# Flamingo layer pair with a 64-expert stage: weights as stationary operand, two experts on the column halves

## The chip, the cores and the metric

The kernel runs on 1 core of one Trainium2 chip. The metric is the device time of one execution in microseconds (us), as a median over runs. TensorE is PE in the profile (its weight loads are PEld), VectorE is DVE, ScalarE is ACT, GpSimd is POOL, and SyncE, which only issues DMAs here, is SP.

## The reference

A tensor x of 4 x 512 tokens by 512 columns goes through two layers, each a cross attention or expert block and then a feed-forward block, with a gate `tanh(g)` on each. All but the last block is as in the kernel before and is not touched. The last block is this one, in fp32:

```python
# E, K, H, F = 64 experts, 6 per token, 512, 192;  T = 2048 tokens here;  CAP = 2 * (512 * 6 // 64) = 96
topk_w, topk_ids = _grouped_topk(x @ gate_w, bias)          # routing weights and experts of each token
buf = ...                                                   # [64, 96, 512]: the tokens of each expert, 96 slots
h = silu(einsum('ech,ehf->ecf', buf, w_gate)) * einsum('ech,ehf->ecf', buf, w_up)
out = einsum('ecf,efh->ech', h, w_down)
y = segment_sum(gathered_out * w, tok, num_segments=Tn)     # w: routing weight of a token for that expert
shared = silu(x @ ws_gate) * (x @ ws_up) @ ws_down
return y + shared
```

The routing weight w enters once per token and expert. As it is one number per row of an expert's output, it may be multiplied into h (before the down product) or into the row of the result.

## The kernel before

The kernel is written by hand, engine by engine, with a semaphore for each hand-over. Each engine carries out its own list in order. Up to about 655 us of the profile it computes the first three blocks, the router and most of the shared expert. Then comes the expert stage, which takes the 64 experts as 32 pairs (`PAIRS`, counter t; e is the expert, 2t or 2t + 1).

Weights. SP loads a pair in `load_pair` (L384): four DMAs of 384 KB (gate and up of each expert, 128 partitions x 4 x 192 fp32, L390) and one of 768 KB (both down matrices, L392). There are `PW` = 7 places for pairs in SBUF. The gate and up loads of pair t wait until the gate and up products of pair t - 7 are done (`gu6_done`), the down load until its down product is done (`y6_done`). Pairs 0 to 4 are loaded before the stage; from pair 5 on the loads are issued in it (L598), after the first eight gathers have landed.

Tokens. GpSimd gathers the 96 rows of an expert (`gather`, L811: 512 columns and 64 routing weights, one of 8 buffers `xg`) and adds the 96 rows of a finished expert to DRAM (`add`, L818: a DMA that reads, adds and writes, to `out` for even experts and `odd_sum` for odd ones, at most one of each kind in flight). Its list is add(e), gather(e + 10).

One expert on the engines:

- `turn_rows` (L1659, PE): 4 transposes of 96 x 128, with every fourth column of the gathered rows (`k:D:KD`, a step of 16 bytes) as stationary operand, into bank e % 2; ACT copies them to `bT` (L1963, `bt`).
- `gate_up6` (L1680, PE): for k in 0..3 one matmul with `bT[:, e % 2, k, :]` (128 x 96) as stationary operand and gate and up weights (128 x 384) as moving operand. The result is [96 tokens, 384] in one bank. An fp32 matmul is two records in the profile.
- ACT takes silu of the gate half (L1968); DVE multiplies it with the up half and with the routing weight (L1302, `hidden`) into `h6`.
- `turn_h6` (L1667, PE): 3 transposes of the pair's `h6` (step of 12 bytes), so that the hidden columns lie on partitions: expert 2t on partitions 0 to 63, 2t + 1 on 64 to 127. DVE copies them to `hT6` (L1309, `hidden_columns`).
- `down6` (L1697, PE): for m in 0..2 and both experts a matmul of 64 rows (stationary 64 x 96, moving 64 x 512) on the row halves of the array; DVE copies the result to `ob` (L1314, `result`), from which GpSimd adds.

PE's order is gate_up6(2t + 2), gate_up6(2t + 3), down6(t); the transposes stand between the matmuls of gate_up6, one after each k. After pair 31 comes a tail: the last adds, `odd_l` read back (L605), the shared expert of the last 512 tokens, and the last stores.

Of the kernel before, what the change touches and what calls it, by code (L numbers as in the profile page):

```python
# [18 lines left out]
D = 512  # L19
# [77 lines left out]
def build(nc, x, ids, ctx, g_xattn, g_ffn, w_gate, w_up, w_down, gamma, gate_w, bias,  # L97
# [9 lines left out]
    with ExitStack() as st:  # L107
# [358 lines left out]
        def tiles_of(a, odd):  # L466
# [6 lines left out]
        row_turned, bt_out, gu6_done, sil6_ready, h6_ready, h6_turned, ht6_out, y6_done, o_ready, merged = (  # L473
            sem(n) for n in ("row_turned", "bt_out", "gu6_done", "sil6_ready", "h6_ready", "h6_turned", "ht6_out", "y6_done",
# [28 lines left out]
        with nc.Block() as block:  # L503
            @block.sync
            def _(sp):
# [94 lines left out]
                sp.wait_ge(gu6_done, 2 * (PAIRS // PW * PW) + 2)  # L600
# [10 lines left out]
            def _(pool):  # L611
# [218 lines left out]
                for e in range(GR, GR + 2):  # L830
# [12 lines left out]
            def _(dve):  # L843
# [453 lines left out]
                def hidden(e):  # L1297
                    t = e // 2
                    dve.wait_ge(sil6_ready, e + 1)
                    if e % 2 == 0:  # L1300
                        need(dve, h6_turned, t - 1)
                    dve.scalar_tensor_tensor(out=h6[0:CAP, t % 2, e % 2, :], in0=bank(2 + e % 2)[0:CAP, F1:2 * F1],  # L1302
                                             scalar=xg[0:CAP, e % GR, D + e:D + e + 1], in1=sg[0:CAP, e % 2, :],
                                             op0=ALU.mult, op1=ALU.mult).then_inc(h6_ready, 1)

                def hidden_columns(t):
                    dve.wait_ge(h6_turned, t + 1)
                    need(dve, y6_done, t - 1)
                    dve.tensor_copy(hT6[:, t % 2].rearrange("p m c -> p (m c)"), bank(6 + t % 2)[:, 0:3 * CAP]).then_inc(ht6_out, 1)  # L1309
# [6 lines left out]
                hidden(0)  # L1316
                hidden(1)
                for r in range(KD):
                    dve.wait_ge(sh_stored[r], 16 * NS // KD)
                dve.wait_ge(sd_done, NS)  # L1320
                for t in range(PAIRS):
                    if t + 1 < PAIRS:
                        hidden(2 * t + 2)
                    hidden_columns(t)
                    if t + 1 < PAIRS:
                        hidden(2 * t + 3)
# [17 lines left out]
            def _(pe):  # L1344
# [310 lines left out]
                def turn_rows(e, k):  # L1655
                    if k == 0:
                        pe.wait_ge(g_in6[e % GR], 16 * (e // GR) + 16)
                        need(pe, bt_out, e - 1)
# [350 lines left out]
```

## Time and profile before

| | us |
|---|---|
| time before, median of 3 runs | 992.57 (989.99 to 995.22) |
| profiled execution: span | 995.4 |
| PE busy in the span | 927.2 |
| DVE, ACT, POOL busy | 630.7, 409.8, 605.1 |

The span runs from the first to the last instruction of one profiled execution; no other time of that execution is recorded. It lies 2.8 us above the median of the runs, and within 0.2 us of the slowest. The page cuts it in 40 slices of 24.9 us; the expert stage is slices 27 to 39, of which DMA is busy for 90% or more in 28 to 37. Matmuls are pipelined, so their durations overlap: the distance between starts is what one costs.

### The profile page before, as it was taken

The page shows a single profiled execution, that of the slowest core. Times are in us where ns is not written, and L with a number is a line of the kernel's source. Part 1 is how long each engine was busy: PE and PEld are TensorE (multiplying, and loading weights), DVE is VectorE, ACT ScalarE, POOL GpSimd, SP SyncE. Part 2 cuts the span into 40 slices and gives each one's busy share as a digit, 9 for nine tenths or more (in the row PEclk, how much of TensorE's full clock was granted, in tenths as well). Part 3 has the DMA queues.
Part 4 walks back from the last instruction along what each step waited for, and adds up shares of the span by engine and source line. Part 5 has one row for each costly group of instructions (what it writes and reads, how often), then busy time and mean ns, then how long its engine had stood idle before and what let it go on. Part 6 is the DMA issues. An engine that isn't in the chain of part 4 may idle for free.

```text
span 995.4 us, 13117 instructions
## 1 busy us (share of the span) xinstructions
PE 927.2 (93%) x4130; PEld 459.4 (46%) x4130; DVE 630.7 (63%) x1124; ACT 409.8 (41%) x896; POOL 605.1 (61%) x550
## 2 busy tenths in 40 slices
PE   5998999969999998999999999989999999999993
PEld 4454555423444433455454454335555555555530
DVE  5896978468988988788888878942222222222222
ACT  5664666424555534666666653321111111111100
POOL 4787787249999996887777740133455445544430
PEclk9999999999999999999999999999999999999996
DMA  8556342193343333500104049379999999999658
GB/s 285 155 192 227 116 139 95 49 168 54 57 73 58 54 53 91 212 22 23 26 28 138 1 162 327 111 242 347 337 346 347 337 340 334 336 330 335 136 87 214
DMA packets 105250, 173.75 MB, mean 175 GB/s; under 512 B 49712, under 2 KB 49856, under 8 KB 104800
## 3 DMA queue, kind: packets, MB, share of 16 engines
q1 hardware_dynamic: 88512, 129.13, 40.3%
q0 software_dynamic: 16672, 43.79, 18.1%
q8 instruction: 35, 0.57, 0.2%
q14 instruction: 31, 0.25, 0.1%
HBM read 130.72 MB, written 35.48 MB: 167 GB/s over the span
## 4 chain that ended last, share of the span: by engine, by line
PE 51%; POOL 14%; DVE 6%; issue 5%; DMA 2%; ACT 1%; DVEq 0%; POOLq 0%; ACTq 0%
PE PS L1680 17%; PE PS L1697 9%; PE PS L1492 6%; PE PS L1521 6%; PE PS L1508 5%; POOL ARENA L727 5%; POOL ARENA L720 4%; PE PS L1659 2%; PE PS L380 2%; DMA SLAB<-odd_sum 1%; DVE ARENA L1282 1%; DVE CT L1281 1%; POOL ARENA L715 1%; POOL ARENA L707 1%; PE PS L1455 1%
## 5 line engine op out<-in xcount | busy, mean ns | idle before, releaser
L779 POOL TENSOR_TENSOR ARENA<-ARENA 128x512 f32<-128x512 f32 x128 | 130.5, 1042 | 43.2 <-DVE ARENA L1094 43.2
L1455 PE MATMUL PS<-SLAB,ARENA 128*128 128x512 bf16 x512 | 116.5, 383 | 10.8 <-DVE ARENA L1021 8.2
L1968 ACT ACTIVATE ARENA<-PS 96x192 f32<-96x192 f32 x64 | 20.9, 326 | 243.2 <-PE PS L1680 243.2
L818 POOL DMA_INDIRECT out<-ARENA,idx x32 | 45.9, 1435 | 120.4 <-DVE ARENA L1314 120.4
L1875 ACT ACTIVATE ARENA<-PS,ARENA 128x512 f32<-128x512 f32 x128 | 86.5, 684 | 39.2 <-DVE ARENA L1088 39.2
L1680 PE MATMUL PS<-SLAB,ARENA 128*96 128x384 f32 x240 | 94.8, 496 | 0.0
L1302 DVE SCALAR_TENSOR_TENSOR ARENA<-PS,ARENA 96x192 f32<-96x192 f32 x64 | 26.4, 413 | 99.8 <-ACT ARENA L1968 99.8
L1455 PEld LDWEIGHTS PS<-SLAB,ARENA 128*128 128x128 bf16 x512 | 49.5, 98 | 75.2 <-issue 19.1
L1314 DVE COPY ARENA<-PS 96x512 f32<-96x512 f32 x64 | 41.1, 682 | 67.1 <-PE PS L1697 62.9
L1088 DVE TENSOR_REDUCE ARENA<-PS 128x2 f32<-128x1024 f32 x64 | 75.5, 1219 | 10.0 <-PE PS L1492 9.7
L811 POOL DMA_INDIRECT ARENA<-rows,idx x64 | 59.8, 934 | 35.1 <-DVE idx L1295 11.2
L1822 ACT ACTIVATE ARENA<-PS 128x512 f32<-128x512 f32 x64 | 38.2, 596 | 87.2 <-PE PS L1455 87.2
L720 POOL TENSOR_TENSOR ARENA<-ARENA 128x1024 f32<-128x1024 f32 x32 | 61.4, 1920 | 19.1 <-DVE ARENA L1030 18.7
L1401 PE MATMUL PS<-CT,XNT 128*128 x152 | 71.3, 613 | 1.8 <-ACT XNT L1753 1.3
L1385 PE MATMUL PS<-CT,ARENA 128*128 x152 | 68.5, 594 | 1.6 <-ACT ARENA L1743 1.6
L1659 PEld LDWEIGHTS PS<-ident,ARENA 96*128 96x128 f32 x256 | 49.9, 197 | 41.3 <-issue 25.6
L1508 PEld LDWEIGHTS PS<-ident,ARENA 128*128 128x128 f32 x512 | 54.7, 141 | 29.3 <-POOL ARENA L779 24.2
L1659 PE MATMUL PS<-ident,ARENA 96*128 96x96 f32 x256 | 66.0, 262 | 2.4 <-DMA ARENA<-rows,idx 2.4
L1476 PE MATMUL PS<-SLAB,ARENA 128*128 128x512 bf16 x256 | 59.5, 381 | 9.3 <-DMA ARENA<-ARENA 6.8
L1492 PE MATMUL PS<-ARENA 64*128 64x512 f32 x256 | 65.2, 624 | 0.9 <-DMA ARENA<-in_ctx 0.6
L1508 PE MATMUL PS<-ident,ARENA 128*128 128x128 f32 x512 | 64.7, 278 | 1.1 <-POOL ARENA L779 0.6
L1521 PE MATMUL PS<-XNT,CT 128*64 128x512 f32 x256 | 61.8, 605 | 0.8 <-ACT XNT L1884 0.8
(282 smaller groups left out, 1832.8 us busy)
## 6 DMA issues: line engine op xcount, KB each, us to landing
SLAB<-in_L_ffn_w_gate SPq DMA_DIRECT2D x30, 384.0 KB, 19.7
SLAB<-in_L_ffn_w_up SPq DMA_DIRECT2D x30, 384.0 KB, 20.4
X<-in_L_ffn_w_down SPq DMA_DIRECT2D x14, 768.0 KB, 18.7
SLAB<-in_L_ffn_w_down SPq DMA_DIRECT2D x10, 768.0 KB, 18.1
CT<-in_L_ffn_w_gate SPq DMA_DIRECT2D x16, 384.0 KB, 20.1
CT<-in_L_ffn_w_up SPq DMA_DIRECT2D x16, 384.0 KB, 20.8
X<-in_ctx SPq DMA_DIRECT2D x4, 1024.0 KB, 8.9
XNT<-in_L_ffn_w_gate SPq DMA_DIRECT2D x16, 256.0 KB, 2.7
```

The lines of the kernel that those rows point to most:

```text
L720: pool.tensor_tensor(blocks(iy[:, h, :]), blocks(inter[:, par, h, :]), spread(iinv[:, h, :]), ALU.mult).then_inc(iy_ready, 1)
L779: last = pool.tensor_tensor(prob[s % 4][:, h, :], prob[s % 4][:, h, :], rec[:, s % 4, h:h + 1].to_broadcast([P, D]), ALU.mult)
L1088: dve.tensor_reduce(nmax[:, s % 4, :], bank(2 * (s % 2), 2).rearrange("p (h d) -> p h d", h=2), AX.X, ALU.max, negate=True).then_inc(max_r ...
L1401: last = pe.matmul(bank(4 + j % 2), aT[:, j % 2, k * P:(k + 1) * P], CT[:, bass.ds(e, 1), k, :].rearrange("p a s -> p (a s)"), start=(k == ...
L1455: last = pe.matmul(bank(b), QT[:, par, k * P:(k + 1) * P], w[:, k, c * D:(c + 1) * D], start=(k == 0), stop=(k == KD - 1))
L1492: last = pe.matmul(bank(2 * (s % 2) + h), qn[rows_h, i % 2, c * P:(c + 1) * P], keys4[rows_h, i % 4, :], start=True, stop=True)
L1508: last = pe.transpose(bank(turned_bank(s, h))[:, k * P:(k + 1) * P], prob[s % 4][:, h, k * P:(k + 1) * P], ident[:, :])
L1521: last = pe.matmul(bank(VBANK)[h * DH:h * DH + DH, :], CT[:, b, k, r * P + h * DH:r * P + h * DH + DH], PT[h][i % 2][:, k, :], start=(k == ...
L1659: last = pe.transpose(bank(e % 2)[:, k * CAP:(k + 1) * CAP], xg[0:CAP, e % GR, k:D:KD], ident[0:CAP, 0:CAP])
L1680: last = pe.matmul(bank(2 + e % 2)[0:CAP, 0:2 * F1].rearrange("p (n f) -> p n f", n=2), bT[:, e % 2, k, :], gate_up_of(e)[:, :, k, :], sta ...
L1697: last = pe.matmul(bank(4 + n)[0:CAP, :], hT6[half, t % 2, m, :], down_of(t)[half, m, :], start=(m == 0), stop=(m == 2))
L1875: last = act.activation(prob[s % 4][:, h, :], bank(2 * (s % 2) + h), ACT.Exp, bias=nmax[:, s % 4, h:h + 1], accum_out=esum[:, s % 4, h:h + 1])
```

## The change

Gate and up products are turned around: the weights are the stationary operand (128 x 64, every third hidden column, `m:F1:3`, a step of 12 bytes) and the tokens `bT` (128 x 96) the moving one. The two experts of a pair write to partitions 0 to 63 and 64 to 127 of the same bank, so each uses one column half of the array. The result comes out with the hidden columns on the partitions, as `down6` wants it: the three transposes `turn_h6`, the buffer `h6` and the copy `hidden_columns` go. Gate and up have a bank each (2 and 3, or 6 and 7). silu and the product run once for a pair, on 128 x 288. The routing weight no longer enters there: ACT copies it from `xg` to a new `share` (a column for each expert) ahead of each `bt`, and `result` multiplies by it instead of copying. `turn_rows` is no longer spread between matmuls but stands ahead of `gate_up6`, eight transposes at once; four experts instead of two are turned before the first product. `bT` has 4 buffers instead of 2, gathers wait for `bt_out` alone, and GpSimd runs 12 experts ahead instead of 10.

```diff
             for n in range(2):
-                need(sp, read, 2 * (t - PW) + n + 1)
+                need(sp, read, t - PW + 1)
...
-        bT = arena(2 * KD * CAP).rearrange("p (r k c) -> p r k c", r=2, k=KD)
-        sg = arena(2 * F1).rearrange("p (r f) -> p r f", r=2)
-        h6 = arena(4 * F1).rearrange("p (r n f) -> p r n f", r=2, n=2)
+        bT = arena(4 * KD * CAP).rearrange("p (r k c) -> p r k c", r=4, k=KD)
+        sg = arena(2 * 3 * CAP).rearrange("p (r f) -> p r f", r=2)
...
+        share = arena(E1)
+        def hidden_banks(t):
+            return (bank(2), bank(3)) if t % 2 == 0 else (bank(6), bank(7))
...
                 def gather(e):
-                    need(pool, row_turned, e - GR + 1)
-                    need(pool, h6_ready, e - GR + 1)
+                    need(pool, bt_out, e - GR + 1)
...
-                    if e + GR + 2 < E1:
-                        gather(e + GR + 2)
+                    if e + GR + 4 < E1:
+                        gather(e + GR + 4)
...
+                def hidden(t):
+                    dve.wait_ge(sil6_ready, t + 1)
+                    dve.wait_ge(gu6_done, t + 1)
                     need(dve, y6_done, t - 1)
+                    dve.tensor_tensor(hT6[:, t % 2].rearrange("p m c -> p (m c)"), hidden_banks(t)[1][:, 0:3 * CAP], sg[:, t % 2, :],
+                                      ALU.mult).then_inc(h6_ready, 1)
                 def result(e):
                     dve.wait_ge(y6_done, e // 2 + 1)
+                    dve.wait_ge(bt_out, e + 1)
                     need(dve, added[e % 2], ((e - OR) // 2 + 1) * 16)
-                    dve.tensor_copy(ob[0:CAP, e % OR, :], bank(4 + e % 2)[0:CAP, :]).then_inc(o_ready, 1)
+                    dve.tensor_scalar(ob[0:CAP, e % OR, :], bank(4 + e % 2)[0:CAP, :], share[0:CAP, e:e + 1], None,
+                                      ALU.mult).then_inc(o_ready, 1)
...
+                def gate_up6(t):
+                    pe.wait_ge(bt_out, 2 * t + 2)
+                    landed, behind = ew_in[t % PW]
+                    pe.wait_ge(landed, behind + 80 * (t // PW + 1))
+                    need(pe, h6_ready, t - 1)
+                    for n, done in enumerate((gate6_done, gu6_done)):
+                        for m in range(3):
+                            for k in range(KD):
+                                for of in range(2):
+                                    half = slice(of * DH, of * DH + DH)
+                                    last = pe.matmul(hidden_banks(t)[n][half, m * CAP:(m + 1) * CAP], gate_up_of(2 * t + of)[:, n, k, m:F1:3],
+                                                     bT[:, (2 * t + of) % 4, k, :], start=(k == 0), stop=(k == KD - 1))
+                        last.then_inc(done, 1)
                 def down6(t):
-                    pe.wait_ge(ht6_out, t + 1)
+                    pe.wait_ge(h6_ready, t + 1)
...
-                gate_up6(0, 2)
-                gate_up6(1, 3)
+                for e in range(4):
+                    turn_rows(e)
+                gate_up6(0)
                 for t in range(PAIRS):
+                    if t + 2 < PAIRS:
+                        turn_rows(2 * t + 4)
+                        turn_rows(2 * t + 5)
                     if t + 1 < PAIRS:
-                        gate_up6(2 * t + 2, 2 * t + 4 if t + 2 < PAIRS else None)
-                        gate_up6(2 * t + 3, 2 * t + 5 if t + 2 < PAIRS else None, t)
+                        gate_up6(t + 1)
                     down6(t)
...
                 def bt(e):
                     act.wait_ge(row_turned, e + 1)
-                    need(act, gu6_done, e - 1)
+                    need(act, gu6_done, e // 2 - 1)
+                    act.activation(share[0:CAP, e:e + 1], xg[0:CAP, e % GR, D + e:D + e + 1], ACT.Copy)
...
+                def silu6(t):
+                    act.wait_ge(gate6_done, t + 1)
+                    need(act, h6_ready, t - 1)
+                    act.activation(sg[:, t % 2, :], hidden_banks(t)[0][:, 0:3 * CAP], ACT.Silu).then_inc(sil6_ready, 1)
+                for e in range(4):
+                    bt(e)
+                for t in range(PAIRS):
+                    silu6(t)
+                    if t + 2 < PAIRS:
+                        bt(2 * t + 4)
+                        bt(2 * t + 5)
```

## Rows read from the trace of the kernel before

**Rows 1.** Windows: stretch; PE, PEld, DVE, ACT, POOL busy; granted clock, DMA share, GB/s.

```profile
800.00:840.00 40.00, 40.00 (x171) 21.05 (x168) 11.55 (x22) 5.63 (x16) 20.19 (x17) 1.00 1.05 334
```

**Rows 2.** Timeline of PE over one pair: start us, us.

```profile
779.63 2.82 PE L1697 MATMUL PS<-XNT,ARENA 64*96 64x512 f32 x12
782.38 0.89 PE L1680 MATMUL PS<-CT,ARENA 128*96 128x384 f32 x2
...
786.04 0.25 PE L1667 MATMUL PS<-ident,ARENA 96*128 96x96 f32 x1
786.12 0.28 PE L1659 MATMUL PS<-ident,ARENA 96*128 96x96 f32 x1
...
788.76 2.82 PE L1697 MATMUL PS<-CT,ARENA 64*96 64x512 f32 x12
```

**Rows 3.** DMA, 680 to 920 us: queues (packets, MB, share of 16 engines); adds (median landing).

```profile
q1 hardware_dynamic: 18283, 59.79, 69.1%
q0 software_dynamic: 9027, 21.44, 35.9%
...
out<-ARENA,idx POOLq DMA_INDIRECT x26, 8.0
```

**Rows 4.** Timeline of SP: issue of the down weights of pairs 5 and 31.

```profile
672.75 0.43 SPq L392 DMA_DIRECT2D CT<-in_L_ffn_w_down  x1
...
907.33 1.95 SPq L392 DMA_DIRECT2D X<-in_L_ffn_w_down  x1
```

**Rows 5.** Landing of those two: size, us from issue to landing.

```profile
CT<-in_L_ffn_w_down SPq DMA_DIRECT2D x1, 768.0 KB, 9.8
X<-in_L_ffn_w_down SPq DMA_DIRECT2D x1, 768.0 KB, 21.6
```

**Rows 6.** Timeline of PE elsewhere: runs of short matmuls, and one on column halves.

```profile
13.37 0.63 PE L1364 MATMUL PS<-SLAB 128*128 128x57 bf16 x16
452.21 2.00 PE L1508 MATMUL PS<-ident,ARENA 128*128 128x128 f32 x16
588.42 5.10 PE L1566 MATMUL PS<-ident,ARENA 128*128 128x128 f32 x40
624.73 3.65 PE L380 MATMUL PS<-XNT,ARENA 128*64 128x512 f32 x16
```

**Rows 7.** Timeline of PEld: weight loads on column halves.

```profile
593.45 0.20 PEld L1576 LDWEIGHTS PS<-XNT,ARENA 128*64 128x64 f32 x4
593.93 0.14 PEld L1576 LDWEIGHTS PS<-XNT,ARENA 128*64 128x64 f32 x2 [0.28 <-issue]
```

**Rows 8.** Lines by form, PEld, whole span: busy us, mean ns of one.

```profile
L1508 PEld LDWEIGHTS PS<-ident,ARENA 128*128 128x128 f32 x512 | 54.7, 141 | 29.3 <-POOL ARENA L779 24.2 <-issue 3.2 <-ACT XNT L1884 0.5
L380 PEld LDWEIGHTS PS<-XNT,ARENA 128*128 128x128 f32 x64 | 11.8, 190 | 15.7 <-issue 15.7
L1566 PEld LDWEIGHTS PS<-ident,ARENA 128*128 128x128 f32 x64 | 7.9, 210 | 1.6 <-DVE ARENA L1163 0.8 <-issue 0.8
L380 PEld LDWEIGHTS PS<-XNT,ARENA 128*64 128x64 f32 x64 | 4.2, 137 | 9.3 <-issue 9.1 <-ACT ARENA L1925 0.2
```

**Rows 9.** Timeline of PE: start of the third expert's rows.

```profile
666.13 0.43 PE L1659 MATMUL PS<-ident,ARENA 96*128 96x96 f32 x1 [0.78 <-DMA ARENA<-rows,idx]
```

**Rows 10.** Timeline of POOL: a gather at the start, and add 54.

```profile
661.29 0.92 POOL L811 DMA_INDIRECT ARENA<-rows,idx  x1 [0.30 <-issue]
...
930.02 1.44 POOL L818 DMA_INDIRECT out<-ARENA,idx  x1 [3.47 <-DVE ARENA L1314]
```

**Rows 11.** Chain that ended last, in order of time, 940 to 996 us.

```profile
946.73 3.40 PE PS L1680 x10
...
956.83 2.84 PE PS L1697 x12
...
963.05 4.32 DMA odd_sum<-ARENA,idx
967.39 14.33 DMA SLAB<-odd_sum
```

More of the change, by code:

```diff
@@ L829, in _ @@
                     pool.wait_ge(sh_stored[r], 16 * NS // KD)
-                for e in range(GR, GR + 2):
+                for e in range(GR, GR + 4):
                     gather(e)
@@ L1320, in _ @@
                 dve.wait_ge(sd_done, NS)
+                hidden(0)
                 for t in range(PAIRS):
                     if t + 1 < PAIRS:
[L1323 to L1326, printed above, removed]
+                        hidden(t + 1)
                     result(2 * t)
@@ L1653, in _ @@
                 shared_two(2, 1)
[L1655 to L1658, printed above, removed]
-                    last = pe.transpose(bank(e % 2)[:, k * CAP:(k + 1) * CAP], xg[0:CAP, e % GR, k:D:KD], ident[0:CAP, 0:CAP])
-                    if k == KD - 1:
-                        last.then_inc(row_turned, 1)
-                def turn_h6(t, m):
-                    if m == 0:
-                        pe.wait_ge(h6_ready, 2 * t + 2)
-                        need(pe, ht6_out, t - 1)
-                    last = pe.transpose(bank(6 + t % 2)[:, m * CAP:(m + 1) * CAP], h6[0:CAP, t % 2, :, m:F1:3], ident[0:CAP, 0:CAP])
-                    if m == 2:
-                        last.then_inc(h6_turned, 1)
@@ L1671, in gate_up6, with turn_rows @@
-                def gate_up6(e, turned=None, hidden_of=None):
-                    pe.wait_ge(bt_out, e + 1)
-                    landed, behind = ew_in[e // 2 % PW]
-                    pe.wait_ge(landed, behind + 80 * (e // 2 // PW + 1))
-                    need(pe, h6_ready, e - 1)
-                    if e < 2:
-                        pe.wait_ge(sh_ready, NS)
-                    for k in range(KD):
-                        last = pe.matmul(bank(2 + e % 2)[0:CAP, 0:2 * F1].rearrange("p (n f) -> p n f", n=2), bT[:, e % 2, k, :],
-                                         gate_up_of(e)[:, :, k, :], start=(k == 0), stop=(k == KD - 1))
-                        if k == KD - 1:
-                            last.then_inc(gu6_done, 1)
-                        if hidden_of is not None and k < 3:
-                            turn_h6(hidden_of, k)
-                        if turned is not None:
-                            turn_rows(turned, k)
+                def turn_rows(e):
+                    pe.wait_ge(g_in6[e % GR], 16 * (e // GR) + 16)
+                    need(pe, bt_out, e - 1)
+                    for k in range(KD):
+                        last = pe.transpose(bank(e % 2)[:, k * CAP:(k + 1) * CAP], xg[0:CAP, e % GR, k:D:KD], ident[0:CAP, 0:CAP])
+                    last.then_inc(row_turned, 1)
@@ new lines, in gate_up6 @@
+                def gate_up6(t):
[3 more added lines that the diff above has]
+                    need(pe, h6_ready, t - 1)
+                    if t == 0:
+                        pe.wait_ge(sh_ready, NS)
+                    for n, done in enumerate((gate6_done, gu6_done)):
+                        for m in range(3):
+                            for k in range(KD):
+                                for of in range(2):
[3 more added lines that the diff above has]
+                        last.then_inc(done, 1)
@@ L1961, in bt @@
                     act.wait_ge(row_turned, e + 1)
-                    need(act, gu6_done, e - 1)
-                    act.activation(bT[:, e % 2].rearrange("p k c -> p (k c)"), bank(e % 2)[:, 0:KD * CAP], ACT.Copy).then_inc(bt_out, 1)
-                def silu6(e):
-                    act.wait_ge(gu6_done, e + 1)
-                    need(act, h6_ready, e - 1)
-                    act.activation(sg[0:CAP, e % 2, :], bank(2 + e % 2)[0:CAP, 0:F1], ACT.Silu).then_inc(sil6_ready, 1)
-                bt(0)
-                bt(1)
-                for e in range(E1):
-                    silu6(e)
-                    if e + 2 < E1:
-                        bt(e + 2)
-                act.wait_ge(h6_ready, E1)
+                    need(act, gu6_done, e // 2 - 1)
+                    act.activation(share[0:CAP, e:e + 1], xg[0:CAP, e % GR, D + e:D + e + 1], ACT.Copy)
+                    act.activation(bT[:, e % 4].rearrange("p k c -> p (k c)"), bank(e % 2)[:, 0:KD * CAP], ACT.Copy).then_inc(bt_out, 1)
+                def silu6(t):
[9 more added lines that the diff above has]
+                        bt(2 * t + 5)
+                act.wait_ge(h6_ready, PAIRS)
                 act.wait_ge(sgu_done, up_count(GCH - 1, 0))
```

28 lines of the change are left out of this document (4 added, 24 removed).

## The prediction

> **What bounds the kernel now.** I read the windows of the expert stage first, then the timeline of PE over one pair, then the DMA queues and the landing times of the weights, and last the end of the chain.
>
> The windows [rows 1] show PE busy without a gap at the full granted clock, while ACT is busy 5.63 us of 40, DVE 11.55 and POOL 20.19. The timeline [rows 2] gives the pace: one down product starts at 779.63, the next at 788.76, so a pair takes 9.13 us. At first sight PE alone sets the stage.
>
> The DMA share in the same window is 1.05. Shares of packets can overlap, so this alone proves little. The landings prove more: the down weights of pair 5 were issued at 672.75 and landed 9.8 us later, at 682.6; those of pair 31 were issued at 907.33 and landed after 21.6 us, at 928.9 [rows 4, 5]. The backlog grew by 12 us although PE held its pace. The DMA engines thus deliver one pair in (928.9 - 682.6) / 26 = 9.47 us, slower than PE consumes one. It doesn't show because 5 pairs were in SBUF before the stage. Pair 31 is ready at 928.9, and PE comes to it (its first product) at 946.73 [rows 11]: 17.8 us of lead are left. This is the number on which the forecast rests: a faster PE eats this lead, and then DMA sets the end.
>
> **The change part by part, per pair.**
>
> *Removed on PE.* Three transposes `turn_h6`, 0.08 us each from start to start (786.04 to 786.12) [rows 2], and 8 gate/up matmuls of 384 columns. All of 9.13 us less the down product (782.38 - 779.63 = 2.75 us) is 6.38 us, for 16 product records and 11 transposes.
>
> *Added on PE: gate and up.* 2 products x 3 column groups x 4 k x 2 experts = 48 fp32 matmuls, two records each: 96 records of 96 moving columns. Three things decide their price.
> First, whether the two column halves work side by side. On L380 they do: 16 records of 512 columns in 3.65 us are, less the last one's 0.60, 7 steps of 0.436 us, so two records share each step [rows 6]; with one after another it would take twice that. The nearest row has 512 columns, mine have 96, and the expert order (two records of one half, then two of the other) is the same.
> Second, the stream: 96 columns at 0.436/512 us are 0.082 us; the single transpose of 96 columns costs 0.08 [rows 2].
> Third, the weight load of 64 columns. Two loads on the two halves lie in 0.14 us, as long as one of them; four lie in 0.20, so the second couple starts 0.06 us after the first [rows 7], below the 0.082 of the stream. Loads lie beside matmuls: in the 16 transposes of L1508 one costs (2.00 - 0.28)/15 = 0.115 us though its load takes 141 ns and its stream 0.107 (128 columns) [rows 6, 8].
> I take 48 steps x 0.087 = 4.2 us. The ends are 3.9 (0.082, nothing added) and 8.0 (96 x 0.083, no overlap of halves).
>
> *The stride.* The new loads read every third fp32. A transpose's load of 128 columns takes 141 ns in a row and 210 at a step of four [rows 8], so a stride costs there up to 69 ns per 128 columns, 35 for 64. An fp32 product's load in a row already takes (190 - 137)/64 = 0.83 ns per column [rows 8], as slow as the strided transpose. Either it stays at that, 0.06 us and hidden, or it adds 35 ns, 0.095 us a step and 4.6 us; or it doubles (rival B). I take the first.
> The Trainium skill (SBUF — State Buffer, Door 1: The DMA port swizzle) says that SBUF has 16-byte lines and that each access that crosses into a new one pays a penalty. At 12 bytes nearly every access does, so by this rule the loads go up; by the row at 141 against 210 it would be 4.6 us, still below.
>
> *Moved on PE.* The 8 transposes of `turn_rows` lose the matmuls that stood between them. Forty strided ones in a row cost (5.10 - 0.28)/39 = 0.123 us each [rows 6], so 0.98 us instead of about 0.7.
>
> *Edges.* The array now goes from full width to column halves to row halves and back, one change more per pair. 2.75 us of down product against 6 steps of 0.436 leave 0.13 us for such edges [rows 2, 6]; I take 0.3 in all. The Trainium skill (TensorEngine Tiling, Tiling Modes) says that changing the tiling mode drains TensorE; with a drain as long as the last record's 0.25 us for each of three changes the pair would cost 0.45 us more, and the end below would not move.
>
> Sum for PE: 0.98 + 4.2 + 2.75 + 0.3 = 8.2 us against 9.13; 0.9 us x 31 = 28 us, if PE alone set the pace.
>
> *ACT, DVE, POOL.* ACT loses one silu and gains two copies of one column per pair; DVE goes from 5 operations to 3. Their shares (1.3 and 2.6 us of a pair, from rows 1) leave room; every result that PE waits for was due a product of another pair earlier, so I cost them at nothing. What hides them is the 2.75 us of down6(t), behind which silu and product of t + 1 lie. `silu6(t)` stands ahead of both `bt` on ACT, but its gate product ended half a product earlier. POOL issues 4 DMAs per pair in 4.6 us. Adds of one kind follow one another, each 8.0 us to land [rows 3]: just under the new pace, with 6 buffers behind.
>
> *Start.* Product 0 now waits for the rows of four experts. Those of the third came at 666.13 [rows 9], the fourth one gather (0.92 + 0.30 us) later [rows 10], so product 0 starts at about 668.0, product 1 at 673.4, and down product 0 ends near 680.5, against 679.2 + 2.8 before. This costs nothing.
>
> **Where it ends.** By PE alone product 31 would start at 673.4 + 30 x 8.2 = 919. By DMA pair 31 lands no earlier than before, 928.9, as the engines were full since 672. It lands later, since adds that came after the weights now come among them. The software queue had 35.9% of 240 us for 26 x 4 DMAs, 0.83 us each [rows 3]. Add 54 was issued at 930.02 [rows 10]; now, with two to three pairs more done by then, some 5 adds move ahead: +4 us, so pair 31 is ready at 933. DMA is late, by 14 us. Behind it come product 31 (4.2), down 30 and down 31 (2 x 2.75) and edges (0.3): 943. Before it was 956.83 + 2.84 = 959.7 [rows 11]. The tail (last add, reading `odd_sum` back in 14.33 us, shared expert) stays, 35.7 us. Span 995.4 - 16.6 = 978.8; from the median 992.57, which is 2.8 below the profiled span, **976.0 us**. A PE pace anywhere up to 8.65 us gives the same.
>
> **The rivals.**
> A. *DMA gives way.* The pace of 9.47 us is that of a queue with a backlog, and weights alone, share 69.1% of 9.13, would need 6.3 us [rows 3]. If the engines take more when asked for more, PE sets the end: product 31 at 919, end at 929, 962 us. Against: a backlog that grew to 21.6 us.
> B. *Slower: the stride doubles the weight load.* 64 columns at 1.66 ns are 0.106, with the 0.011 us by which the strided transposes exceed their 0.112 us load, 0.117 a step [rows 6, 8]: 5.6 us, pair 9.65. It decides from 5.1 us of product on (0.106 a step). Product 31 starts at 675 + 30 x 9.65 = 964.5, end 976, +16.5: 1009 us.
> C. *Slower: the records go one by one.* A pair has 116 matmuls and as many loads in place of 39. The only row with more of them per us is L1364, 16 in 0.63 us, 0.029 each [rows 6], but only 16 of them; for 96 in a row, with DMA full, the trace has nothing. Without overlap 8.0 us, pair 12.0, end near 1053: 1086 us. Half of that gives 1020 to 1040.
> D. *Nothing moves.* The two slow effects take what PE gains, or the adds delay the last weights by 15 us instead of 4: 988 to 997.
>
> **How the numbers follow.** Forecast (968 to 985) 0.58; A 0.08; D 0.10; B 0.12; C 0.12. About 0.5%, 5 us, is what a measurement of this kernel can tell from no change. Faster by more: 0.66; within: 0.10; slower: 0.24. The range goes from A's end to just above B, 960 to 1012, and leaves out C and the far side of A.
>
> **What the profile will show.** Right: 96 records of 128*64 by 96 columns per pair in about 4.2 us; PE gapless at first, at about 8.2 us a pair, and from about pair 23 on waiting for `in_L_ffn_w_down` or the other weights, about 1.3 us a pair; down product 31 ending near 943; DMA full until 933. Wrong: a step of over 0.106 us (B if loads are longer, C if they are not), weights of pair 31 before 925 (A), or a wait of PE for ACT, DVE or a gather, which I have priced at nothing.

## The result, and the profile after

| | before | after |
|---|---|---|
| time, median of 9 runs | 993.49 us (989.59 to 998.63) | 986.79 us (982.94 to 988.53) |
| profiled execution: span | 995.4 | 986.6 |
| first gather issued | 658.64 | 654.59 |
| last down product ends | 959.65 | 949.98 |
| from there to the end | 35.7 | 36.6 |

The ratio is 0.9915, with an interval of 0.9889 to 0.9942: 8.4 us off the time before, by medians 6.7. The forecast was -16.6 us and 976.0, in a range of 968 to 985. The direction is right, the gain half of what I said or less, and the time lies between the forecast and rival D (988 to 997). The time of the profiled execution of after is 988.36, 1.6 us above its median.

All that stands ahead of the expert stage varies by some us from run to run: the first gather was issued between 654.2 and 662.1 in the profiles of this study. So I count the stage from there ("after the first gather"). Before it took 959.65 - 658.64 = 301.0 us, after 949.98 - 654.59 = 295.4. The forecast put it at 301.0 - 16.6 = 284.4. Of the 8.8 us between the two spans only 5.6 belong to the stage; 4.05 lie ahead of it, and the tail gave back 0.9.

One pair on PE, from PE's timeline of after (start, duration, line, operation, count):

```profile
787.84 4.50 PE L1668 MATMUL PS<-ARENA,SLAB 128*64 128x96 f32 x96
792.27 2.82 PE L1680 MATMUL PS<-SLAB,ARENA 64*96 64x512 f32 x12
795.02 1.21 PE L1652 MATMUL PS<-ident,ARENA 96*128 96x96 f32 x8
```

These rows answer to [rows 2]. There are 96 records to a pair. The product takes 4.43 us to the next start, the down product 2.75, the transposes 1.14 (the next product starts at 796.16). A pair is 8.32 us where before it was 9.13. The product started every 8.32 us from 679.68 (pair 2) to 812.80 (pair 18). Then it changes:

```profile
832.08 6.00 PE L1668 MATMUL PS<-ARENA,CT 128*64 128x96 f32 x96 [2.02 <-issue]
838.01 2.82 PE L1680 MATMUL PS<-CT,ARENA 64*96 64x512 f32 x12
840.76 1.20 PE L1652 MATMUL PS<-ident,ARENA 96*128 96x96 f32 x8
842.32 4.52 PE L1668 MATMUL PS<-ARENA,SLAB 128*64 128x96 f32 x96 [0.36 <-ACT ARENA L1943]
...
853.03 5.86 PE L1668 MATMUL PS<-ARENA,SLAB 128*64 128x96 f32 x96 [2.31 <-issue]
...
902.13 4.52 PE L1668 MATMUL PS<-ARENA,CT 128*64 128x96 f32 x96 [2.17 <-issue]
...
912.98 6.02 PE L1668 MATMUL PS<-ARENA,SLAB 128*64 128x96 f32 x96 [2.45 <-issue]
```

"issue" is a wait that the view puts on nothing. The DMA issues tell what it is. Row of SP's timeline for the down weights of pair 20, and the row of the DMA view for that issue (size, us to landing):

```profile
807.82 1.25 SPq L392 DMA_DIRECT2D X<-in_L_ffn_w_down  x1
```

```profile
X<-in_L_ffn_w_down SPq DMA_DIRECT2D x1, 768.0 KB, 24.2
```

807.82 + 24.2 = 832.0, and product 20 starts at 832.08. Worked out in the same way pair 22 landed at 853.0 (its product starts at 853.03), pair 25 at 883.0 (883.08) and pair 27 at 902.0 (902.13). I read the short waits that name ACT L1943 as the same: pair 25 carries that name (0.70 us) and starts as its weights land. From pair 19 (821.66) to pair 28 (912.98) PE takes one pair in 91.32 / 9 = 10.15 us: the weights set its pace.

The windows of after (PE, PEld, DVE, ACT, POOL busy, granted clock, DMA share, GB/s) show both regimes beside [rows 1]:

```profile
760.00:800.00 40.00, 40.00 (x568) 30.50 (x566) 8.85 (x14) 7.36 (x25) 22.18 (x19) 1.00 1.06 320
800.00:840.00 40.00, 37.51 (x490) 28.17 (x488) 7.90 (x13) 5.88 (x20) 21.55 (x20) 0.96 1.05 326
840.00:880.00 40.00, 34.49 (x464) 26.48 (x462) 7.45 (x12) 5.87 (x20) 19.73 (x17) 0.96 1.06 328
```

PE is full until 800 and busy for 37.51 and 34.49 of 40 us later. The DMA share is 1.05 or 1.06 in all of them, as before, but the GB/s are lower: 320 to 328 against the 334 of [rows 1]. The queues over the same stretch as [rows 3]:

```profile
DMA packets 26496, 78.84 MB, mean 328 GB/s; under 512 B 3592, under 2 KB 3592, under 8 KB 26465
...
q1 hardware_dynamic: 17202, 56.45, 67.4%
q0 software_dynamic: 9263, 21.93, 37.3%
```

The weights moved 56.45 MB in these 240 us, before 59.79; gathers and adds 21.93, before 21.44.

The end, from SP's queue and PE's timeline of after:

```profile
919.12 1.23 SPq L392 DMA_DIRECT2D X<-in_L_ffn_w_down  x1
```

```profile
938.31 4.50 PE L1668 MATMUL PS<-ARENA,X 128*64 128x96 f32 x96
942.74 2.82 PE L1680 MATMUL PS<-X,ARENA 64*96 64x512 f32 x12
947.16 2.82 PE L1680 MATMUL PS<-X,ARENA 64*96 64x512 f32 x12 [1.60 <-DVE ARENA L1310]
```

The last down weights are issued 264.5 us after the first gather, before at 248.7 [rows 4]. The DMA view has no landing for this issue, but the hardware queue's last packets stand in 934.9 to 935.3, this row, and it has none later:

```profile
q1 hardware_dynamic: 5, 0.01, 4.2%
```

In `after_nops`, which counts as a repeat of after (see the experiments), the landing comes 0.3 us behind the last packet (935.6 and 935.3). So the weights were complete at about 935.6, 281.0 us after the first gather; before 270.3 (928.9 - 658.64), and forecast 274.4. Behind them came 14.4 us (949.98 - 935.6) where I had 10.

So the stage misses the forecast by 11.0 us: the weights land 6.6 later than forecast, and 4.4 more lie behind them. (That 935.6 is so near the forecast's 933 is luck: the stage began 4.05 us earlier than before.) The experiments ask three things: is it the DMA at all, why does it take 10.7 us more than before, and what do the edges cost.

### The profile page after: what moved, and what is told of

It reads as the page before. It is cut to its first block, busy times and chain, and to the rows that moved or that the text cites. A ratio compares the mean times of both kernels' runs of the same rounds, so it can differ in the third digit from the quotient of the medians.

```text
span 986.6 us, 17838 instructions
## 1 busy us (share of the span) xinstructions
PE 903.8 (92%) x6594; PEld 511.9 (52%) x6594; DVE 606.4 (61%) x1060; ACT 411.4 (42%) x928; POOL 610.1 (62%) x550
## 4 chain that ended last, share of the span: by engine, by line
PE 50%; POOL 13%; issue 6%; DVE 6%; DMA 2%; ACT 2%; DVEq 0%; POOLq 0%; ACTq 0%
PE PS L1668 15%; PE PS L1680 9%; PE PS L1514 6%; PE PS L1485 6%; PE PS L1501 6%; POOL ARENA L730 4%; POOL ARENA L723 4%; PE PS L1652 3%; PE PS L380 2%; DVE ARENA L1284 1%; DVE CT L1283 1%; PE PS L1448 1%; POOL ARENA L718 1%; PE PS L1469 1%; POOL ARENA L710 1%
## 5 line engine op out<-in xcount | busy, mean ns | idle before, releaser
L1303 DVE TENSOR_TENSOR ARENA<-PS,ARENA 128x288 f32<-128x288 f32 x32 | 14.7, 458 | 165.6 <-issue 144.4
L1310 DVE TENSOR_SCALAR ARENA<-PS,ARENA 96x512 f32<-96x512 f32 x64 | 44.9, 742 | 71.9 <-PE PS L1680 65.2
L1942 ACT ACTIVATE ARENA<-ARENA 96x1 f32<-96x1 f32 x64 | 13.0, 203 | 156.7 <-PE PS L1652 156.6
L1668 PE MATMUL PS<-ARENA,SLAB 128*64 128x96 f32 x1440 | 72.5, 265 | 5.9 <-issue 4.8
L820 POOL DMA_INDIRECT odd_sum<-ARENA,idx x32 | 45.8, 1430 | 51.7 <-DMA odd_sum<-ARENA,idx 46.9
L1668 PEld LDWEIGHTS PS<-ARENA,SLAB 128*64 128x64 f32 x1440 | 70.2, 179 | 7.6 <-issue 5.3
L1501 PEld LDWEIGHTS PS<-ident,ARENA 128*128 128x128 f32 x512 | 54.7, 140 | 29.4 <-POOL ARENA L782 24.2
```

The lines of the kernel that those rows point to most:

```text
L820: pool.indirect_dma_start((out, odd_sum)[e % 2], bass.IndirectOffsetOnAxis(ap=idx[0:CAP, e:e + 1], axis=0), ob[0:CAP, e % OR, :], None, co ...
L1501: last = pe.transpose(bank(turned_bank(s, h))[:, k * P:(k + 1) * P], prob[s % 4][:, h, k * P:(k + 1) * P], ident[:, :])
L1668: last = pe.matmul(hidden_banks(t)[n][half, m * CAP:(m + 1) * CAP], gate_up_of(2 * t + of)[:, n, k, m:F1:3], bT[:, (2 * t + of) % 4, k, :] ...
```

## The experiments

Ratios are against runs of the kernel before, measured beside each version on the same chip. The expectations name the theories as they stood when each was written; the text names them by what they say.

**Is DMA the bound? Half of the weights' bytes.** `after_half` and `before_half` load, from pair 7 on, only half of each weight tile into its place.

```diff
-                    sp.dma_start(dst, view[:, 2 * t + n, :]).then_inc(ew_in[t % PW][0], 16)
+                    wide = KD * F1 if t < PW else KD * F1 // 2
+                    at = KD * F1 * (2 * n + g)
+                    sp.dma_start(gate_up[:, at:at + wide], view[:, 2 * t + n, 0:wide]).then_inc(ew_in[t % PW][0], 16)
...
-            sp.dma_start(down, ew_down_v[:, t, :]).then_inc(ew_in[t % PW][0], 16)
+            wide = 3 * D if t < PW else 3 * D // 2
+            sp.dma_start(down[:, 0:wide], ew_down_v[:, t, 0:wide]).then_inc(ew_in[t % PW][0], 16)
```

> The changed kernel, but from pair 7 on every weight DMA moves half of its bytes into half of its place (the rest of the place keeps an older pair), so that the DMA engines have room; instructions, semaphores and PE's work are the same. Theory 1 (DMA sets the end of the changed kernel: its PE waits from about 820 us on): the waits go, products start every 8.32 us to the end, product 31 at about 671.4 + 30 x 8.32 = 921, end of the last down product near 933 instead of 950, time about 17 us below the changed kernel, near 970. Rival (PE waits for ACT, DVE, a gather or an add): waits and time stay, near 986.

> The kernel before with the same halved weight DMAs from pair 7 on. Theory 1 (before, PE alone sets the pace and the backlog of DMA is hidden by the pairs in SBUF): pace 9.13 us and time stay, 990 to 996, only landing times fall. Rival (DMA already costs something before, through contention with gathers and adds): 5 us or more faster.

`after_half` took 972.95 us, ratio 0.9788 (0.975 to 0.9826), and `before_half` 992.97, ratio 1.0002 (0.9982 to 1.0022). A window and the end of PE's timeline of `after_half`:

```profile
840.00:880.00 40.00, 40.00 (x572) 30.71 (x570) 8.85 (x14) 7.36 (x25) 22.43 (x20) 1.00 0.93 245
```

```profile
924.64 4.50 PE L1670 MATMUL PS<-ARENA,X 128*64 128x96 f32 x96
929.07 2.82 PE L1682 MATMUL PS<-X,ARENA 64*96 64x512 f32 x12
933.49 2.82 PE L1682 MATMUL PS<-X,ARENA 64*96 64x512 f32 x12 [1.60 <-DVE ARENA L1312]
```

PE is full where it waited before, and all of its products stand 8.32 us apart. The stage takes 276.4 us. So the same change of bytes is worth nothing in the kernel before and about 14 us in the changed one (986.79 to 972.95; by the ratios 1.3%). Before, PE alone set the end; now DMA does. This is the forecast's mechanism, shown from both sides. Without the bound by DMA the change saves 301.0 - 276.4 = 24.6 us of the stage.

**Is it the strided load?** `after_contig` reads 64 hidden columns in a row instead of every third, which computes with the hidden columns in another order.

```diff
-... gate_up_of(2 * t + of)[:, n, k, m:F1:3],
+... gate_up_of(2 * t + of)[:, n, k, m * DH:(m + 1) * DH],
```

> The changed kernel with the stationary weights read in a row (64 neighbouring columns) instead of at a step of three; the hidden columns then don't meet their down weights, so the output is another. Tells the stride's price and whether it slows the DMA engines. The stride as I see it: loads fall from about 175 to 137 ns, the step of two records stays near 0.089 us, pace 8.3 us, time the same within 2 us. Rival 1 (the stride sets the step): step 0.085 or less, pace below 8.1. Rival 2 (strided reads of SBUF by PE slow the writes of the DMA engines): DMA throughput from 700 to 760 us rises from 327 to about 340 GB/s, and the time falls by 6 us or more.

Weight loads by form, of after and then of `after_contig` (count | busy, mean ns | idle):

```profile
L1668 PEld LDWEIGHTS PS<-ARENA,SLAB 128*64 128x64 f32 x1440 | 70.2, 179 | 7.6 <-issue 5.3 <-ACT ARENA L1943 1.4
```

```profile
L1668 PEld LDWEIGHTS PS<-ARENA,SLAB 128*64 128x64 f32 x1440 | 63.3, 142 | 8.9 <-issue 6.9 <-ACT ARENA L1943 1.0
```

And two rows of PE's timeline of `after_contig`, one pair apart:

```profile
742.22 4.18 PE L1668 MATMUL PS<-ARENA,SLAB 128*64 128x96 f32 x96
...
750.21 2.03 PE L1668 MATMUL PS<-ARENA,X 128*64 128x96 f32 x43
```

The stride costs 37 ns a load and 0.33 us a pair (8.32 against 7.99). In steps, a product without its last record's 0.25 us, over 47.5: 0.089 us against 0.083. The Trainium skill (SBUF — State Buffer, Door 1: The DMA port swizzle) has a penalty for each access that crosses into a new 16-byte line; the loads agree with it, at 179 against 142 ns. But most of the longer load lies beside the stream: two records' loads grow by 74 ns together and their step by 6. The product is far from rival B's 5.6 us. I had expected the step to stay at 0.089 and the pace at 8.3: here the rival's numbers came (0.085 or less, below 8.1), so the stride does set the step, by 6 ns. Its effect on DMA is small or none: 330 GB/s in 700 to 760 against 327 in after, where 340 would have made strided reads the cause. The time is the same: 988.97 us, ratio 0.9932 (0.9899 to 0.9965), and the last down weights are issued 260.8 us after the first gather. A faster PE buys nothing here; it only begins to wait earlier (144 us after the first gather, after 167).

**Do instruction fetches take DMA time?** The changed kernel has more PE instructions, and q8 (instruction) moved 0.41 MB in the stretch of [rows 3] instead of 0.13. `after_nops` adds 64 empty instructions per pair on ACT and on DVE.

```diff
+                    for n in range(64):
+                        stand(act)
```

> The changed kernel with 64 empty instructions per pair more on ACT and as many on DVE, both of which idle for most of a pair: 4096 instructions, 256 KB of instruction fetches. Theory 2 (the changed kernel's 4900 additional PE instructions are fetched by the same DMA engines that bring the weights, and this took some 8 us from them): DMA throughput falls again by about as much, last weights some 7 us later, time 5 to 9 us more, near 993. Rival (fetches cost nothing, throughput fell for another reason): throughput and time stay within 2 us, provided the empty instructions keep nobody waiting.

Inconclusive: the page shows no instruction more and the same row for the queue as after has,

```profile
q8 instruction: 54, 0.88, 0.4%
```

so the edit caused no fetches, and its 987.51 us (0.9936, 0.9902 to 0.9971) say nothing on them. It serves as a repeat of after: last down weights issued 259.1 us after the first gather and landed 279.0, stage 290.7, 332 GB/s in 760 to 840 where after has 323. The profile of after is thus on the slow side of its own kind. And PE's waits look otherwise in the repeat. From 840 on PE also waits for gathered rows, not for weights alone:

```profile
859.48 0.72 PE L1654 MATMUL PS<-ident,ARENA 96*128 96x96 f32 x4 [0.94 <-DMA ARENA<-rows,idx]
```

This wait is within a pair's transposes; there are five of 0.63 to 1.22 us between 840 and 910.

**Earlier loads.** SP holds pair 5's loads back until eight gathers have landed. `after_early` and `before_early` drop that.

```diff
-                sp.wait_ge(g_in6[GR - 1], 16)
```

> The changed kernel, but SP issues the weights of pair 5 without waiting for the eighth gather (the line sp.wait_ge(g_in6[GR - 1], 16) goes), which held it for 9.4 us. Theory 1 (in the changed kernel DMA sets the end): the weights start some 9 us earlier, while the engines are otherwise idle or half busy with the gathers, so the last of them land 5 to 8 us earlier, and the time falls by 4 to 7 us, to about 981. Rival (PE's own path sets the end): the gathers get company, the first product starts later, time the same or 2 us more.

> The kernel before with that wait of SP taken out as well. Theory 1 (there PE sets the end and has 18 us of lead on the weights): nothing moves but the lead, time 991 to 996, or 1 us more as the first gathers get company. Rival: it gains as much as the changed kernel does.

`after_early` took 988.12 us, ratio 0.9922 (0.9892 to 0.9953): the gain that I expected did not come. `before_early` took 997.35, ratio 1.0027 (1.0001 to 1.0053), no gain either. SP's queue of `after_early`, and PE's timeline:

```profile
657.08 0.39 SPq L390 DMA_DIRECT2D CT<-in_L_ffn_w_gate  x1
...
663.50 0.50 SPq L392 DMA_DIRECT2D X<-in_L_ffn_w_down  x1
673.50 0.33 SPq L390 DMA_DIRECT2D SLAB<-in_L_ffn_w_gate  x1
```

```profile
664.70 0.92 PE L1651 MATMUL PS<-ident,ARENA 96*128 96x96 f32 x4 [4.50 <-DMA ARENA<-rows,idx]
...
667.20 6.25 PE L1667 MATMUL PS<-ARENA,SLAB 128*64 128x96 f32 x96
```

The loads do start 9.4 us earlier (2.9 us after the first gather instead of 12.3), but the gathers come among them: PE waits 4.50 us for rows, and product 0 starts 13.0 us after the first gather instead of 9.2. The places are full after two pairs, and pair 7 is only loaded when product 0 is done, at 673.50. The last issue is at 259.7. Much of the time that DMA seemed to waste at the start was needed by the gathers.

**PE's reads, or the DMA engines themselves?** `after_quarter` does one k of four in gate and up, so that PE is idle for a third of the time and issues a quarter of its product instructions.

```diff
-                            for k in range(KD):
+                            for k in range(1):
```

> The changed kernel with only the first of four k of each gate and up product (24 records in place of 96 per pair), all DMAs as they are: PE needs some 5 us per pair and can't be the bound, so this gives the pace of the DMA engines alone. Theory 3 (what PE does in the changed kernel, reading two streams of weights and two of tokens from SBUF, slows the DMA writes there): pace near 9.5 us a pair, DMA throughput about 340 GB/s as before, last down product 5 us or more before that of the changed kernel. Rival (the engines' own limit with weights, gathers and adds in step is about 10.1 us a pair): pace 10.0 to 10.3 from the start, throughput 320 to 330, end and time within 3 us of the changed kernel.

980.19 us, ratio 0.9842 (0.9792 to 0.9892). With PE needing about 5 us a pair, DMA alone sets this kernel:

```profile
871.99 1.64 PE L1668 MATMUL PS<-ARENA,X 128*64 128x96 f32 x24 [3.80 <-issue]
```

```profile
915.68 1.41 SPq L392 DMA_DIRECT2D X<-in_L_ffn_w_down  x1
```

The last down weights are still issued only 260.0 us after the first gather, and DMA moves 327 GB/s in 700 to 760, as after does (327). PE's reads for gate and up are a quarter here, and q8 (instruction) moves 0.16 MB in 680 to 920 instead of 0.41. So neither these reads nor the instruction fetches slow the DMA. I read the 260 us as what the engines give when something always stands in both queues. The stage ends at 287.2 only because less lies behind the last weights.

**The pace of gathers and adds.** `after_slow` keeps everything of the changed kernel and puts one more fp32 matmul of 128 x 512 before each down product.

```diff
+                    pe.matmul(bank(4), ident[:, :], down_of(t)[:, 0, :], start=True, stop=True)
```

> The changed kernel with one more fp32 matmul of 512 columns ahead of each down product (overwritten at once), about 0.87 us, so that PE's pace is about 9.15 us a pair, as it was in the kernel before. It sorts out why the DMA engines brought a pair in about 10.1 us and not in 9.47. Theory 4 (the faster PE brings gathers and adds forward, so they take their time from the weights): the weights come as early as in the kernel before, last down weights issued some 248 us after the first gather instead of 259 to 264, PE never waits for long, and the time is at most 4 us above the changed kernel although PE has 27 us more to do. Rival (something else in the changed kernel slows the engines): last issue still at 259 or more, time 990 or more.

```profile
760.62 4.50 PE L1668 MATMUL PS<-ARENA,X 128*64 128x96 f32 x96
765.05 1.12 PE L1677 MATMUL PS<-X,ident 128*128 128x512 f32 x2
766.11 2.82 PE L1681 MATMUL PS<-X,ARENA 64*96 64x512 f32 x12
```

```profile
909.57 1.23 SPq L392 DMA_DIRECT2D X<-in_L_ffn_w_down  x1
```

1005.78 us, ratio 1.0122 (1.009 to 1.0154). Two readings. The time: the new matmul costs 1.06 us, a pair 9.37, above the 9.13 of before, with no gap, so PE sets the end again (13 us over before, 19 over after, more than I expected). The DMA: at this pace the last down weights are issued 250.0 us after the first gather, as before (248.7) and 10 to 14 us earlier than in the changed kernel, with all its instructions, strides and buffers. In 760 to 840 it moves 338 GB/s, the kernel before 338, after 323 and `after_nops` 332; from the first load of the stage to the last weights it is 334, 337, 327 and 328, so most of the rate is back, not all. So it is not what PE's instructions are that makes the weights late; the faster pace does, and it acts on the other queue. GpSimd's rows up to the last down issue show that, first of after (640 to 919), then of `after_slow` (640 to 909); count | busy, mean ns | idle before:

```profile
L813 POOL DMA_INDIRECT ARENA<-rows,idx x64 | 59.8, 934 | 30.4 <-issue 16.4 <-DVE idx L1297 11.2 <-ACT ARENA L1943 1.5
L820 POOL DMA_INDIRECT out<-ARENA,idx x27 | 38.8, 1439 | 56.5 <-DMA out<-ARENA,idx 41.3 <-DVE ARENA L1310 13.6 <-issue 1.6
L820 POOL DMA_INDIRECT odd_sum<-ARENA,idx x27 | 38.7, 1435 | 50.1 <-DMA odd_sum<-ARENA,idx 46.5 <-DVE ARENA L1310 2.0 <-issue 1.5
```

```profile
L813 POOL DMA_INDIRECT ARENA<-rows,idx x60 | 56.0, 933 | 29.2 <-issue 18.0 <-DVE idx L1297 11.2
L820 POOL DMA_INDIRECT out<-ARENA,idx x24 | 34.5, 1439 | 95.5 <-DVE ARENA L1310 87.7 <-DMA out<-ARENA,idx 7.8
L820 POOL DMA_INDIRECT odd_sum<-ARENA,idx x24 | 34.5, 1437 | 9.5 <-issue 6.1 <-DMA odd_sum<-ARENA,idx 3.4
```

In after 118 gathers and adds went ahead of the last weights, in `after_slow` 108 (before: 59 gathers and 50 adds). And in after GpSimd waits 88 us for its own earlier adds to land, in `after_slow` 11. The reason is in after's DMA view of 680 to 920 (median landing):

```profile
odd_sum<-ARENA,idx POOLq DMA_INDIRECT x27, 8.5
```

Of each kind one add may be in flight. It lands after 8.5 us and a pair takes 8.32, so the next add is held up; in `after_slow` it is 8.3 against 9.37.

**What a gather and an add cost.** `after_half_adds` writes 48 of 96 rows; `after_half_gathers` reads 48 of 96 from expert 8 on.

```diff
-... bass.IndirectOffsetOnAxis(ap=idx[0:CAP, e:e + 1], axis=0), ob[0:CAP, e % OR, :] ...
+... bass.IndirectOffsetOnAxis(ap=idx[0:CAP // 2, e:e + 1], axis=0), ob[0:CAP // 2, e % OR, :] ...
```

> The changed kernel with each add of 48 rows instead of 96 (the output lacks the other rows). Measures what an add takes from the weights. By the queue's share before (0.83 us for each gather or add) the 58 adds that come before the last weights give back 58 x 0.41 = 24 us, the last down weights are issued at 236 to 240 us after the first gather instead of 259 to 264, and PE sets the end, near 970. If an add costs twice as much as I took it to, 1.7 us: last issue below 225.

> The changed kernel with each gather from the ninth on of 48 rows instead of 96. The same for a gather: at 0.83 us each, 56 x 0.41 = 23 us, last down weights issued at 237 to 241 us, time near 970.

972.09 us, ratio 0.9783 (0.974 to 0.9825), and 972.61, ratio 0.9788 (0.9746 to 0.983). Their last down issues:

```profile
885.33 1.51 SPq L392 DMA_DIRECT2D X<-in_L_ffn_w_down  x1
```

```profile
889.63 0.81 SPq L392 DMA_DIRECT2D X<-in_L_ffn_w_down  x1
```

These are 230.5 and 232.3 us after the first gather, against 260.0 of `after_quarter`. By those issues GpSimd had given out 54 adds and 64 gathers in `after_quarter`, 50 half adds and 61 gathers in `after_half_adds`, 48 adds and 60 gathers (52 of them halves) in `after_half_gathers`. With a and g for a whole one and half of it for a half one, 29 a + 3 g = 29.5 and 6 a + 30 g = 27.7: an add is worth 0.94 us and a gather 0.73, 0.84 in the mean. (If a half one costs more than half, a whole one costs more than this.) I had 0.83 from their share in [rows 3]. But these two kernels also moved more GB/s (351 and 343 in 760 to 840, `after_quarter` 331). As an estimate, if 5 us of each difference were the rate's, the prices would be 0.78 and 0.60; so 0.83 is at the upper end. PE is gapless at 8.32 us in both kernels, so either cut alone lifts the bound.

`after_half_gathers` also speaks on the rate. Its row of POOL up to the last down issue (640 to 889), and its hardware queue from the first load to the last weights (670.27 to 910.3):

```profile
L821 POOL DMA_INDIRECT out<-ARENA,idx x24 | 34.5, 1439 | 79.5 <-DMA out<-ARENA,idx 66.0 <-DVE ARENA L1311 13.5
```

```profile
q1 hardware_dynamic: 19440, 63.71, 72.6%
```

Its adds wait 66 us for their own kind, and yet the weights' packets are as quick as before: 2.74 us of all engines per MB (72.6% of 240.0 us for 63.71 MB), where the kernel before has 2.77, `after_quarter` 2.81 and after 2.85. Adds that wait for one another do not by themselves slow the weights.

**How far ahead the gathers run.** `after_ahead10` goes back to 10 experts ahead.

```diff
-                    if e + GR + 4 < E1:
-                        gather(e + GR + 4)
+                    if e + GR + 2 < E1:
+                        gather(e + GR + 2)
```

> The changed kernel with GpSimd 10 experts ahead as before, not 12. If two gathers more in flight at the start, or the order of gathers and adds, took the DMA engines' time: last weights 2 us earlier or more. As I see it: no difference, 985 to 989.

989.07 us, ratio 0.9963 (0.9935 to 0.9992); last issue at 257.0, stage 295.2. The time isn't told from after, whose interval overlaps. The sign that I had set for the other reading did come: the last issue is 2.1 us earlier than in `after_nops` and 7.5 earlier than in after. Two gathers fewer ahead of it are worth 1.5 us of that (2 x 0.73), and in 760 to 840 DMA moves 334 GB/s, `after_nops` 332. So the gathers in flight cost the weights little, if anything. But PE is held by something else here. From 746.87 to 913.85 it waits 0.25 to 1.22 us for gathered rows in nearly every pair, such as

```profile
875.84 0.72 PE L1652 MATMUL PS<-ident,ARENA 96*128 96x96 f32 x4 [0.88 <-DMA ARENA<-rows,idx]
```

and waits for no weights. With 10 ahead the gathers set PE's pace, and what the weights gained is lost again.

**Both edges at once.** `best` drops SP's wait and lets the last pair's down product write to banks 6 and 7, which are free by then, so that it needn't wait for DVE to read banks 4 and 5.

```diff
+        def down_bank(t, n):
+            return bank(4 + n) if t + 1 < PAIRS else hidden_banks(t)[n]
...
-                    need(pe, o_ready, 2 * t)
+                    if t + 1 < PAIRS:
+                        need(pe, o_ready, 2 * t)
```

> after_early, and the last pair's down product goes to banks 6 and 7 instead of 4 and 5, so that it doesn't wait for DVE to copy the pair ahead (1.60 us of idle PE before the last down product in the changed kernel). If that wait lies on the path: 1 to 1.6 us less than after_early. If the last add or the reading back of odd_sum hides it: the same.

```profile
942.09 5.39 PE L1683 MATMUL PS<-X,ARENA 64*96 64x512 f32 x24
```

Both down products run as one, the wait of 1.60 us is gone. The stage takes 288.6 us, against 290.8 of `after_early`. The time is 989.04 us, ratio 0.9934 (0.9908 to 0.9961): 2 us are below what this measurement tells apart, and no version here that does all the work beats the changed kernel.

## Why the prediction had the direction right and the size wrong

**PE's sum held.** 0.98 + 4.2 + 2.75 + 0.3 = 8.2 us, measured 8.32: the transposes 1.14, the product with its edge 4.43, the down product 2.75. The step was 0.089 us where I took 0.087. The two column halves overlap (rival C is out: 4.5 us of product, not 8). The strided load was not left at its old length, as I had taken it: it grew by 37 ns, my other branch (35), but the step by 6 ns only, far from rival B. (B's 0.117 a step rests on a strided load of 0.112 us that no row has; [rows 8] give 0.210 for 128 columns.) The changes of array mode fit in the 0.3. The Trainium skill (TensorEngine Tiling, Tiling Modes) has each change drain TensorE; with the length that I had assumed for a drain a pair would have been 8.7, and the trace shows 8.32.

**The mechanism held.** PE gapless at first, waits for weights later, from pair 19 or 20 instead of 23, and DMA sets the end. Rival A, that DMA gives way, is out: last weights at 281.0 us after the first gather, not earlier than before.

**The step that failed: that the last weights come only 4 us later, at 933.** That step took the pace of a full DMA, 9.47 us a pair, as it was and added five adds. The last weights came 10.7 us later than before. In parts:
- Of the 4 us for adds about 2.6 came. From the first load to the last weights 86.81 MB went through before and 87.74 after; of the 0.93 MB, 0.64 are gathers and adds, three of 0.21 MB, at 0.84 us each at most.
- About 2 us belong to this one profile: in `after_nops` and `after_quarter` the last weights landed 279.0 and 278.7 us after the first gather, not 281.0.
- About 6 us are left in every version whose DMA has to keep up: the engines move less. From first load to last weights it was 337 GB/s before, 327 in after, 328 in `after_nops` and 329 in `after_quarter`, at the same share of 1.05. The forecast had nothing for this. `after_quarter` excludes PE's gate and up reads and the instructions, and `after_slow` shows that it comes with the faster pace. In all of these versions GpSimd's adds wait for one another, but so they do in `after_half_gathers`, whose weights are as quick as before. What slows the packets stays open.

The trap was the share. A full 1.05 looks like the engines' limit in any kernel, but 338 GB/s (before) and 332 or 323 (`after_nops`, after) hide under it. After, pair 20 landed 127.0 us after pair 8 (705.0 to 832.0), 10.6 us a pair; before the same twelve pairs took 9.5 each (707.4 to 821.5).

**The second term that was short: 10 us behind the last weights.** It was 14.4. 1.60 is the last down product's wait for DVE to empty banks 4 and 5. The kernel before has a wait in that place too, for another cause (1.23 us, on L1309's `hidden_columns`), and I had the rows of its end [rows 11] but added only durations. Another 2.7 is that product 31 started at 938.31, that much after the weights, as PE was gapless but behind since pair 28: that pair started late, on its own weights, at 912.98, and its product took 6.02 us instead of 4.50. In `after_nops` product 31 does start as its weights land (935.71, landing 935.6). The products between are as I had them.

**Priced at nothing:** ACT never held PE for long; in this profile the waits that carry its name are 0.36 to 0.74 us, and the one that could be set beside a landing, pair 25's, was for weights. DVE did at the end only, as above. The gathers did not in this profile after product 0, but in `after_nops` they did, by 0.63 to 1.22 us in five pairs, and more often in `after_ahead10`: I had named such a wait as a sign of being wrong, and it was there. The same goes for the adds. I had 8.0 us to land beside a pair of 8.2 and left it at that, and in after 8.5 against 8.32 made GpSimd wait 88 us. Product 0 started earlier than I had it, 9.2 us after the first gather instead of 9.4, but took 6.56 us; it cost nothing.

## What to carry to other kernels

While the transfers stay as they are, a faster engine can win at most the lead that prefetched buffers give, so set the end of the last transfer beside the end of the engine before any sum; halving the bytes in both kernels shows in two runs which of them leads. The pace of a full DMA isn't a constant: here it was 337 GB/s while PE held back GpSimd's transfers and 327 to 329 when it no longer did. Count what more will go ahead of the last transfer, leave some per cent for the rate, and look past the busy share at the GB/s. Where a transfer takes as long as the new pace and only one may be in flight, its queue becomes a wait of its own. And take a second profile of the same kernel before a difference of 3% in a rate, or the name of a wait, is given a cause.

## What I had not expected of the hardware

A wait cost more than its length. After waits of about 2 us the next product often took 6.00, 5.86 or 6.02 us in place of 4.50 (832.08, 853.03, 912.98 above). After waits of 2.10 and 2.17 us it took 4.50 and 4.52 (874.00, 902.13), so it isn't every time. The granted clock tells the two apart, first in the product at 853.03, then in that at 902.13:

```profile
853.00:856.00 3.00, 2.97 (x38) 3.00 (x40) 0.00 (x0) 0.00 (x0) 1.75 (x3) 0.50 1.04 325
902.10:906.60 4.50, 4.47 (x98) 4.41 (x98) 0.00 (x0) 0.41 (x1) 2.36 (x2) 1.00 1.06 356
```

After the first wait TensorE was granted half of its clock for a while (0.50, that is 1.2 of 2.4 GHz), after the second it stayed at 1.00. While DMA leads this is hidden, unless it happens near the end, as with pair 28. In `after_quarter`, where PE waits for almost every pair, the granted clock is 0.79 in 760 to 840, and one down product there took 4.80 us (797.05) in place of 2.82.
